# Denominators from sums of key blocks made on GpSimd, and other slots for scatters, statistics, low halves and residual loads

**Profiler page.** The page is one execution under the profiler, slowest core; times in us unless marked ns, Lnnn a source line. Parts: engine busy times, 40 slices in busy tenths (PEclk is TensorE's granted clock), DMA queues, the critical chain, the costliest instruction groups (busy, mean ns, idle before and its releaser), DMA issues. The chain is left out here.

```text
span 2552.7 us, 48721 instructions
## 1 busy us (share of the span) xinstructions
PE 2313.5 (91%) x15466; PEld 1155.6 (45%) x15466; DVE 1577.1 (62%) x4870; ACT 1082.1 (42%) x1849; POOL 1112.3 (44%) x1622
## 2 busy tenths in 40 slices
PE   3788999999999999999989999999998885999997
PEld 1334444444444444444444444444443443666664
DVE  4355657665657575757666666666666663666664
ACT  3344434433344344444434343434343313666664
POOL 2223234343434343434343435253533344677775
PEclk8799999999999999999999999999999897999999
DMA  4212122222222222222221222222212015888886
GB/s 163 67 42 59 50 68 52 66 59 62 57 68 57 61 56 68 58 65 66 59 67 53 72 62 60 59 59 59 59 42 75 1 52 174 231 237 228 235 237 122
DMA packets 180850, 222.52 MB, mean 87 GB/s; under 512 B 37776, under 2 KB 119792, under 8 KB 180624
## 3 DMA queue, kind: packets, MB, share of 16 engines
q1 hardware_dynamic: 154000, 177.58, 23.9%
q0 software_dynamic: 26624, 42.12, 7.5%
HBM read 112.65 MB, written 56.46 MB: 66 GB/s over the span
## 5 line engine op out<-in xcount | busy, mean ns | idle before, releaser
L915 DVE CUSTOM_DVE_ANT_0 junk<-scores,maskrow 128x512 f16<-128x512 f32 (+3 forms) x1024 | 458.1, 486 | 151.5 <-PE scores L522 92.9
L648 ACT ACTIVATE probs<-scores_T 128x512 f32<-128x512 f32 x640 | 368.9, 598 | 230.3 <-PE scores_T L537 227.4
L1031 POOL TENSOR_SCALAR_AFFINE_SELECT probs<-probs 128x256 f32<-128x256 f32 x512 | 193.4, 415 | 394.4 <-ACT probs L648 393.7
L522 PE MATMUL scores<-stack_k,stack_q 96*128 96x512 f16 (+3 forms) x1024 | 252.0, 308 | 72.7 <-DVE nmax L915 69.0
L1040 POOL DMA_INDIRECT slots_dram<-rec,idx x256 | 264.1, 1031 | 91.7 <-issue 83.9
L537 PE MATMUL scores_T<-stack_q,stack_k 97*128 97x512 f16 (+3 forms) x1024 | 248.7, 304 | 24.6 <-ACT probs L648 15.8
L1017 POOL TENSOR_TENSOR xres<-xres,bo 128x512 f32<-128x512 f32 x64 | 81.3, 1270 | 328.7 <-DMA xres<-in_x 328.3
L546 PE MATMUL o_ps<-probs,v 128*32 128x512 f32 (+3 forms) x2048 | 165.5, 468 | 46.5 <-POOL probs L1031 42.6
L172 PE MATMUL dense<-xT_hi,wqkv_hi 128*128 128x512 f16 x512 | 196.6, 384 | 1.5 <-DVE xT_lo L886 1.5
L173 PE MATMUL dense<-xT_lo,wqkv_hi 128*128 128x512 f16 x512 | 195.4, 382 | 0.0
L174 PE MATMUL dense<-xT_hi,wqkv_lo 128*128 128x512 f16 x512 | 195.2, 381 | 0.0
(11 more groups left out here) (229 smaller groups left out, 5436.1 us busy)
## 6 DMA issues: line engine op xcount, KB each, us to landing
stack_q<-split_q SPq DMA_DIRECT2D x384, 64.0 KB, 2.0
stack_k<-split_k SPq DMA_DIRECT2D x384, 64.0 KB, 2.0
out<-xres SPq DMA_DIRECT2D x67, 256.0 KB, 3.2
xres<-in_x SPq DMA_DIRECT2D x64, 256.0 KB, 3.2
x2n_dram<-x2n SPq DMA_DIRECT2D x16, 1024.0 KB, 4.4
ex_raw_wg<-in_W_gate SPq DMA_DIRECT2D x32, 512.0 KB, 4.2
ex_raw_wu<-in_W_up SPq DMA_DIRECT2D x32, 512.0 KB, 5.2
ex_raw_wd<-in_W_down SPq DMA_DIRECT2D x32, 512.0 KB, 8.7
```

Source lines behind the costliest of these rows:

```text
L522: last = pe.matmul(bank[:, at:at + cols], c["stack_q"][0:SROWS, hg, h, qt * P:(qt + 1) * P], c["stack_k"][0:SROWS, hg, h, 0:cols], start=T ...
L648: act.activation(to, at, ACT.Exp, scale=SCALE / (QS * QS)).then_inc(exp_done, 1)
L915: last = dve.tensor_tensor_reduce(out=c["junk"][:, f % 2, at:at + cols], in0=ps["scores"][f % 2][:, at:at + cols], in1=c["maskrow"][:, SEQ ...
L1031: last = pool.affine_select(out=blk, in_=blk, compare_op=ALU.is_ge, fill=0.0, base=0, pattern=[[0, 2], [1, P]], channel_multiplier=-1)
```

**Starting point.**

| what | value |
|---|---|
| time, median of 3 runs | 2546.36 us |
| the profiled execution's own time | 2554.66 us |
| its span | 2552.7 us |
| PE busy | 2313.5 us (91%) |
| VectorE (DVE) busy | 1577.1 us (62%) |
| GpSimd (POOL) busy | 1112.3 us (44%) |
| ScalarE (ACT) busy | 1082.1 us (42%) |
| mean granted clock of TensorE | 0.968 of full |

**Task.**

```python
# 16 sequences of 512 tokens, hidden size 512, 16 heads of 32
x = x + attention(layernorm(x))
x = x + moe(layernorm(x))            # 32 experts, top 4, and a shared expert

# attention, of each sequence and head:
scores = k @ q.T / sqrt(32)
scores = triu(scores) - 10000 * tril(ones, -1)
attn   = softmax(scores, axis=2)     # row: key-side token n, columns: t >= n survive
out    = attn @ v                    # then out @ Wo + bo
```

**Patch.**

- The denominators: GpSimd adds, for each pair of heads, the second, third and fourth block of `probs` (384, 256 and 128 columns) into a new buffer `psum`, in three dependent additions right after the triangle masks of that pair. The product with ones then runs over the first 128 columns of `probs` and the 384 of `psum`: 8 calls of 128 or 384 columns in place of 16 of 512, 384, 256 or 128.
- Slots within a quarter: that product goes from 25 to 27, the reciprocals from 26 to 28, the low half of the attention from 32 to 35.
- The 16 scatters go from slots 86 to 101 into four groups of four; the statistics of the first norm go from slots 76, 79, 81, 83 to 82, 84, 86, 88 (the scales and the norm follow 2 and 5 slots behind them).
- On the sync engine the last stack transfers of k are mixed with the residual loads and the stores.

```diff
-DEN_SLOT = {base + 25: q for q, base in enumerate(QUARTER)}
-RDEN_SLOT = {base + 26: q for q, base in enumerate(QUARTER)}
+DEN_SLOT = {base + 27: q for q, base in enumerate(QUARTER)}
+RDEN_SLOT = {base + 28: q for q, base in enumerate(QUARTER)}
...
-ALO_SLOT = {base + 32: q for q, base in enumerate(QUARTER)}
+ALO_SLOT = {base + 35: q for q, base in enumerate(QUARTER)}
...
-STAT_SLOT = {slot: t for t, slot in enumerate((76, 79, 81, 83))}
+STAT_SLOT = {slot: t for t, slot in enumerate((82, 84, 86, 88))}
...
-SCATTER_SLOT = {slot: n for n, slot in enumerate(range(86, 102))}
+SCATTER_SLOT = {slot: n for n, slot in enumerate((*range(64, 68), *range(91, 95), *range(97, 101), *range(104, 108)))}
...
                 if proj:
                     place_maxima(i, 0)
-                    stack("k", 1)
-                for t in range(TT):
-                    if fin and t > 0:
+                for t in range(1, TT):
+                    if proj:
+                        stack("k", t - 1, 1)
+                    if attn:
+                        load_residual(i, t - 1, fin)
+                    if fin:
                         store(b, t)
-                    if attn and t > 0:
-                        load_residual(i, t - 1, fin)
...
             def denominators(s, hg):
-
                 n = s * HG + hg
-                pe.wait_ge(tri_done, (n + 1) * 2)
+                pe.wait_ge(summed, (n + 1) * 2 * 3)
                 pe.wait_ge(exp_done, (n + 1) * FILLS)
-                columns(ps["scores_T"][1], lambda kt, h: c["ones"][:, 0:HD]).then_inc(den_done, 1)
+                for at, x in ((0, c["probs"][:, :, 0:P]), (P, c["psum"])):
+                    for h in range(GH):
+                        last = pe.matmul(ps["scores_T"][1][h * HD:(h + 1) * HD, at:at + x.shape[2]], c["ones"][:, 0:HD], x[:, h, :], start=True, stop=True)
+                last.then_inc(den_done, 1)
...
+            def block_sums(s, hg, p):
+
+                n = (s * HG + hg) * 2 + p
+                pool.wait_ge(tri_done, n + 1)
+                if p == 0:
+                    need(pool, den_done, s * HG + hg)
+                heads = slice(2 * p, 2 * p + 2)
+                to, of = c["psum"], c["probs"]
+                pool.tensor_tensor(to[:, heads, :], of[:, heads, P:SEQ], of[:, heads, PCOL[1]:PCOL[1] + 384], ALU.add).then_inc(summed, 1)
+                pool.wait_ge(summed, n * 3 + 1)
+                pool.tensor_tensor(to[:, heads, P:384], to[:, heads, P:384], of[:, heads, PCOL[2]:PCOL[2] + 256], ALU.add).then_inc(summed, 1)
+                pool.wait_ge(summed, n * 3 + 2)
+                pool.tensor_tensor(to[:, heads, 256:384], to[:, heads, 256:384], of[:, heads, PCOL[3]:PCOL[3] + P], ALU.add).then_inc(summed, 1)
...
                     if attn and slot in TRI_SLOT:
                         triangles(i - 1, *TRI_SLOT[slot])
+                        block_sums(i - 1, *TRI_SLOT[slot])
```

More of the change, by code:

```diff
@@ L310, in sequences @@
         nm_placed = [sem("nm_placed0"), sem("nm_placed1")]
-        st_done, exp_done, tri_done = sem("st_done"), sem("exp_done"), sem("tri_done")
+        st_done, exp_done, tri_done, summed = sem("st_done"), sem("exp_done"), sem("tri_done"), sem("summed")
         den_done, den_read, o_done, att_done = sem("den_done"), sem("den_read"), sem("o_done"), sem("att_done")
@@ L400, in stack_ready, with stack @@
                     settle(sp)
[L402 to L408, removed]
+            def stack(name, n, half):
+                groups, part = slice(half * SHG, (half + 1) * SHG), {"q": (0, 1, 0), "k": (0, 0, 1)}[name][n]
+                for h in range(GH):
+                    sp.dma_start(c["stack_" + name][n * HD:(n + 1) * HD, groups, h, :],
+                                 c["split_" + name][part][h * HD:(h + 1) * HD, groups, :]).then_inc(stacked[half], 16)
             def turn(i, par, proj, attn, fin, nxt):
@@ L420, in turn @@
                     stack_ready(i, 0)
-                    stack("q", 0)
-                    stack("k", 0)
+                    for name in ("q", "k"):
+                        for n in range(3):
+                            stack(name, n, 0)
                 if nxt:
@@ L437, in turn @@
                     stack_ready(i, 1)
-                    stack("q", 1)
+                    for n in range(3):
+                        stack("q", n, 1)
                 if fin:
@@ L1342, in transformer_block @@
             c["probs"] = sb("probs", [P, GH, PROBS])
+            c["psum"] = sb("psum", [P, GH, SEQ - P])
             c["glu"], c["att"], c["denT"] = sb("glu", [P, 2, 512]), sb("att", [P, SEQ]), sb("denT", [P, SEQ])
```

**Predicted.** PE was taken to bound the first stage. Shorter product -91, first quarter +43, fourth quarter +16 and fewer waits for maxima -14 gave -46 us, so 2500 us, range 2460 to 2550.

**Outcome.** The kernel now needs 3.4% more time.

| | before | after |
|---|---|---|
| time, median of 8 runs | 2548.7 us (2541.07 to 2552.3) | 2636.06 us (2632.67 to 2637.61) |
| ratio to before, 95% interval | | 1.0344 (1.0332 to 1.0357) |
| span of the profiled execution | 2552.7 us | 2633.9 us |
| PE busy | 2313.5 us | 2261.8 us |
| PE idle (span less busy) | 239.2 us | 372.1 us |

The account below looks back on a forecast made before the run.

Parts of the forecast that it names:

- The shorter product saves 1.42 us a group, 91 us in all: On PE, the product with ones streams 512 columns per head, not 1280: 0.94 us a group instead of 2.36.
- The additions take 4.2 us a pair of heads, some 540 us: On GpSimd, additions of 1.9, 1.3 and 0.6 us with waits between, twice a group; room on average, but order counts.
- The first quarter pays 2.9 us a turn, 43 us: GpSimd's additions delay second masks and product with v by 4.2 us; earlier residual loads return 1.3; 15 turns.
- The fourth quarter costs 1 us a turn, 16 us: On GpSimd, twelve scatters, masks and additions crowd the quarter's end; 1 us a turn was put on it.
- The moves take away a third of PE's wait for maxima, 14 us: Later low half and spread scatters cut about a third of 8.4 us in 400, some 14 over 2050 us.
- The strongest way to the other side: First and fourth quarters both deliver masks 4.2 us late: 8.4 us a turn against 5.7 saved, 43 us lost, 2590 us.

**Why the prediction was wrong.**

The prediction was 2500 us, a gain of 46 us; measured was a loss of 87 us (2636.06 against 2548.7). The main cause is the length of GpSimd's additions in a queue that also delivers the masks for the product with v. With the additions cut to 16 columns of a head (most of each sum left out), and everything else kept, the kernel took 2522.42 us, 0.8% under the kernel before, and PE's idle time ahead of the product with v fell from 136.0 to 41.1 us; with the additions and the short product with ones alone, and no move, it took 2685.48 us, 1.0565 of the time before. Below, a turn is one step of the pipeline over the 16 sequences, and a quarter is the attention of four of the 16 heads in it.

- *The shorter product saves 1.42 us a group, 91 us in all.* Right in direction, a little too large: the two parts took 0.43 and 0.83 us, 1.08 us from the first start to the last end, so 1.28 us less than 2.36, about 82 us. Not all of it reaches the end even without long additions: from the moves alone (2555.24 us) to the moves, the short product and the cut additions (2522.42 us) are 33 us. In the second PE idles 31 us more (264.0 against 232.9 us by span less busy time), 18 of them ahead of the transposed scores: as it seems, PE came sooner to exponentials that did not.
- *The additions take 4.2 us a pair of heads, some 540 us.* Right: 1.84, 1.29 and 0.75 us and the gaps between, 496 us busy.
- *The first quarter pays 2.9 us a turn, 43 us.* Too large. Its idle time ahead of the product with v went from 18.1 to 45.8 us over the run, 28 us more. Both parts of the term are in the runs: the moves without the additions took it down to 3.3 us, and with the short product it was 6.5 us with the additions cut and 45.8 us with them in full. GpSimd's wait for the residual loads fell from 328.3 to 72.5 us, not by the earlier loads alone: it was 189.7 us with all moves and no additions, and 171.9 us with the additions and no move.
- *The fourth quarter costs 1 us a turn, 16 us.* This is the step that failed. The quarter's idle time went from 3.4 to 84.5 us over the run, 81 us more, 4.4 to 7.6 us in each full turn. The prediction named what crowds there, twelve scatters, masks and additions, but put an allowance on it and did not add it up: in one turn eight scatters took 10.2 us, the first masks and additions 6.2, four more scatters 4.8, the second masks 1.5. Started at 1079.67 us, that ends at 1102.6 us; PE was ready for the product with v at 1096.9 us. In the twelve full turns this queue, from its first scatter to the end of the second masks, took 22.7 to 23.0 us, 19.4 to 20.3 us with the additions cut, and 18.2 to 19.0 us with all moves but no additions. From full to cut additions it lost 3.1 us on average, and PE's wait 4.0 us. The additions are not all of it: with the moves alone the quarter's idle time was already 32.2 us, and with the additions cut 31.6 us, so 53 of the 81 us are the additions' length and most of the rest came with the moves. Nor is the term one quarter's: with the scatters moved out of the fourth quarter and the statistics put back the kernel took 2567.74 us, as with the statistics alone put back (2567.97 us), and the waits stood in the third and first quarters (51.1 and 55.6 us).
- *The third quarter was not in the sum.* It gave back 19 us: its idle time ahead of the product with v went from 24.2 to 5.1 us (2.3 us with the moves alone).
- *The moves take away a third of PE's wait for maxima, 14 us.* By themselves they took more: PE's idle time ahead of the scores went from 72.7 to 44.4 us with the moves and no additions. The additions took it back: 97.6 us with them and no move, 69.5 us with both. What the moves bring besides was not in the sum: the statistics, now at slots 82 to 88, keep VectorE busy until the attention of the third quarter is normalised, and ScalarE waits for that with the next exponentials behind it. VectorE's row, then ScalarE's, after the change:

```profile
1063.72 1.33 DVE L749 COPY grep<-top 128x12 f32<-128x12 f32 x1
...
1077.80 0.68 DVE L941 SCALAR_TENSOR_TENSOR att<-o_ps,att 128x512 f32<-128x512 f32 x1
```

```profile
1078.51 0.63 ACT L658 ACTIVATE aT_hi<-att 128x512 f16<-128x512 f32 x1 [3.68 <-DVE att L941]
...
1079.53 0.59 ACT L652 ACTIVATE probs<-scores_T 128x512 f32<-128x512 f32 x1
```

PE's wait for exponentials rose from 15.8 to 58.0 us. It is 40.3 us with the moves alone, 27.7 us with the additions alone, and 26.3 us with only the statistics put back, so the statistics' place makes most of it. That one edit took the kernel from 1.0344 to 1.0106 of the time before, some 61 us. With it the idle time ahead of the fourth quarter's product fell from 84.5 to 36.5 us, and GpSimd's wait for the statistics from 141.0 to 78.9 us; that the earlier scales and scatters made the difference is argued from this, not shown. Without the additions all the moves together cost only 13 us.

- *Not in the sum: the clock after a wait.* The granted clock in the four stretches before, in and behind the wait of 5.71 us (length, busy time and instructions of PE, its weight loads, VectorE, ScalarE and GpSimd, granted clock, DMA share, GB/s):

```profile
1090.00:1096.90 6.90, 5.83 (x36) 3.19 (x33) 5.93 (x16) 2.70 (x6) 6.50 (x8) 1.00 0.24 57
1096.90:1102.60 5.70, 0.00 (x0) 0.00 (x0) 1.87 (x8) 0.60 (x1) 4.74 (x8) 0.65 0.45 119
1102.60:1107.00 4.40, 4.40 (x38) 1.74 (x39) 0.00 (x0) 0.02 (x1) 3.81 (x3) 0.68 0.26 62
1107.00:1113.00 6.00, 6.00 (x40) 2.54 (x39) 2.91 (x6) 0.58 (x1) 1.27 (x1) 1.00 0.27 89
```

It was full up to the wait, 0.68 in the 4.4 us behind it, where matmuls ran at the lower level of 1.2 GHz for part of the time, and full again after. The product with v took 3.75 us there and 2.36 us in all full turns of the second and third quarters, which had no wait; over the run it took 189.6 us in place of 165.5.

The strongest way to the other side was in the prediction, masks 4.2 us late in two quarters and 2590 us; the measured way is that one, smaller in the first quarter (28 us over the run), larger in the fourth (81 us) and with the wait for exponentials on top.

What is open: how much of the loss goes through VectorE. Its busy time rose by 59 us, to 1635.7 us; it was 1629 to 1639 us in the five kernels with the additions in full and 1574 to 1587 us in the three without or with the cut ones. The copy at 1063.72 us, shown above, ended at 1065.05 us, where GpSimd's addition of 1063.20 us ended at 1065.02; with cut additions that copy takes 0.19 us on average, not 1.26. The Trainium skill, "SBUF — State Buffer", section "Who interferes with whom", says that GpSimd shares one of VectorE's two pairs of ports, that a VectorE copy is among the instructions that can take this pair, and that whoever issues first keeps it for the whole instruction; this trace agrees with that, by that copy. One way through VectorE shows no difference: in the fourth quarter GpSimd's last scale of the first norm, ahead of the scatters, waited 3.9 us for VectorE in every full turn of the kernels with all moves, with the additions in full, cut or left out. For the rest, no run held VectorE back without also lengthening GpSimd's queue, so the two shares are not told apart.

**What to carry to other kernels.**

Work moved to an engine with half its time free is paid for where that engine's queue stands in front of something the critical engine waits for: add up the queue from its last wait to that delivery, instruction by instruction, and compare the end with the time at which the critical engine arrives. Where the queue was full here, moving its neighbours away moved the wait to another delivery. And of a saving on the critical engine a part can go at the next producer that did not get faster: here 82 us of shorter product were worth some 33 us, with GpSimd's additions cut to almost nothing.

**What the runs showed of the hardware.**

- GpSimd's addition of two operands in float32 took 1837 ns for 768 columns, 1285 for 512 and 754 for 256 (2.4, 2.5 and 2.9 ns a column), but 251 to 264 ns for 32 columns. So a cut to a twenty-fourth of the columns still cost a seventh of the time.
- A small VectorE copy (12 columns) that met one of GpSimd's additions or masks lasted until that one ended: in the changed kernel 15 of the 16 took 1.33 us and ended 0.03 us after an addition of 768 columns; before, 13 of the 16 took 0.33 to 0.42 us and ended 0.03 us after a mask. Beside a scatter it took 0.17 us then, and with the moves alone all 16 took 0.17 us. In the four other kernels with full additions most copies met no addition, and the mean was 0.33 to 0.46 us.
- TensorE's granted clock, 1.00 before a wait of 5.71 us, was 0.65 over the wait and 0.68 over the 4.4 us behind it, then 1.00 again.
